# Last attention body of a conv, attention and expert pipeline: expert chunks placed beside the second LayerNorm and the router, and the last image stored by chunks

**Trace summary.** One profiled execution on the slowest core, in us unless ns is written; L12 is line 12 of the kernel. 1 busy time (PEld: TensorE's weight loads), 2 busy tenths in 40 slices (PEclk: granted clock), 3 DMA queues, 4 the chain that ended last, 5 costly groups with the idle time before them and its releaser, 6 DMA issues.

```text
span 784.4 us, 17364 instructions
## 1 busy us (share of the span) xinstructions
PE 663.3 (85%) x7032; PEld 405.9 (52%) x7032; DVE 500.4 (64%) x1178; ACT 422.3 (54%) x761; POOL 242.9 (31%) x382
## 2 busy tenths in 40 slices
PE   0666797799889997899889997999889988994795
PEld 0444565465556565556556555656546555553342
DVE  6655346775678567866677576865777567355653
ACT  1233463665476656565566546566556547554442
POOL 1133433332350524243252325152343235122000
PEclk9985699899999999999999999999999999996698
DMA  6450205020501214120510232120511000100011
GB/s 180 89 127 1 45 6 126 1 41 6 120 11 43 44 37 96 42 45 3 130 29 15 46 78 53 42 46 7 125 42 29 18 7 2 42 2 1 15 28 41
DMA packets 6511, 36.48 MB, mean 47 GB/s; under 512 B 1248, under 2 KB 1824, under 8 KB 5536
## 3 DMA queue, kind: packets, MB, share of 16 engines
q1 hardware_dynamic: 5152, 28.96, 16.6%
q0 software_dynamic: 1280, 6.42, 3.5%
HBM read 21.19 MB, written 6.42 MB: 35 GB/s over the span
## 4 chain that ended last, share of the span: by engine, by line
PE 59%; DVE 16%; ACT 13%; issue 4%; POOL 4%; DMA 2%; SPq 0%; DVEq 0%; ACTq 0%; POOLq 0%
PE pz L1297 9%; PE py L1281 6%; PE pc L1281 5%; PE pt L1156 5%; PE pc L1110 4%; PE pc L1144 4%; PE pt L1071 4%; ACT split L565 4%; ACT hid L607 3%; PE pb L1207 2%; PE pc L1318 2%; ACT L607 2%; PE pt L1247 2%; PE pb L1318 2%; DVE ss L830 2%
## 5 line engine op out<-in xcount | busy, mean ns | idle before, releaser
L607 ACT ACTIVATE hid<-pz 128x392 f32<-128x392 f32 x256 | 122.7, 503 | 71.4 <-PE pz L1297 69.1
L1297 PE MATMUL pz<-split,w 128*128 128x392 f16 x512 | 129.7, 340 | 23.2 <-ACT hid L607 14.7
L457 POOL TENSOR_TENSOR split_tok<-xln,split_tok 98x512 f16<-98x512 f32 x64 | 78.3, 1249 | 125.1 <-ACT split_tok L556 125.1
L980 DVE TENSOR_TENSOR hg<-pb,hid 128x392 f32<-128x392 f32 x128 | 72.1, 564 | 41.2 <-PE pb L1318 25.0
L980 DVE TENSOR_TENSOR hg<-pc,hid 128x392 f32<-128x392 f32 x128 | 71.9, 561 | 36.0 <-ACT hid L607 23.7
L438 POOL TENSOR_TENSOR xp<-xf,xp 64x784 f16<-64x784 f32 x30 | 48.1, 1634 | 146.2 <-ACT xp L514 146.2
L1297 PEld LDWEIGHTS pz<-split,w 128*128 128x128 f16 x512 | 35.6, 99 | 86.6 <-ACT hid L607 53.0
L575 ACT ACTIVATE expk<-pt 98x512 f32<-98x512 f32 x64 | 37.4, 596 | 54.8 <-PE pt L1156 54.8
L450 POOL TENSOR_TENSOR res<-res,cg 128x392 f32<-128x392 f32 x32 | 31.5, 1016 | 110.5 <-DVE cg L920 110.5
L1281 PE MATMUL pc<-hg,all 128*64 128x392 f32 x256 | 56.7, 522 | 9.0 <-DVE hg L980 9.0
L835 DVE TENSOR_TENSOR xln<-xc,root 98x504 f32<-98x504 f32 x64 | 48.8, 798 | 18.9 <-POOL root L477 18.6
(11 more groups left out here) (213 smaller groups left out, 1236.8 us busy)
## 6 DMA issues: line engine op xcount, KB each, us to landing
xf<-in_x SPq DMA_DIRECT2D x14, 784.0 KB, 8.2
res<-in_x SPq DMA_DIRECT2D x16, 392.0 KB, 11.4
out_y<-t POOLq DMA_DIRECT2D x16, 392.0 KB, 4.3
xs<-xp SPq DMA_DIRECT2D x8, 420.5 KB, 3.9
xs<-xp SPq DMA_DIRECT2D x8, 413.2 KB, 5.4
zsh<-zt SPq DMA_DIRECT2D x72, 12.7 KB
all<-in_pack SPq DMA_DIRECT2D x1, 907.5 KB, 10.0
xf<-in_x SPq DMA_DIRECT2D x2, 448.0 KB, 6.1
```

What stands on the lines that cost most here:

```text
L457: g.tensor_tensor(split_tok[:, t, C:P], xln[:, t, :], split_tok[:, t, 0:C], ALU.subtract).then_inc(done, 1)
L607: s.activation(hid[j % 4][:], pz[j % 2][:, 0:CK], ACT.Gelu, scale=1.0 / (TS * WS)).then_inc(h_act, 1)
L980: v.tensor_tensor(hg[j % 4][:], pw[j % 2][:, 0:CK], hid[j % 4][:], ALU.mult).then_inc(hg_ready, 1)
L1297: last = mm(pz[h][:, 0:CK], w1_16[:, part, p, :], split2[m.par][:, o:o + CK], start=(part == 0), stop=(part == 1))
```

**Timings so far.**

| | before |
|---|---|
| median of 3 runs | 786.2 us (785.23 to 789.5) |
| profiled execution's own time | 786.21 us |
| its span | 784.4 us |
| PE / DVE / ACT / POOL busy, whole span | 85% / 64% / 54% / 31% |
| granted TensorE clock, mean of the span | 0.944 |

**Task.**

```python
x = x + conv(gn(x))                   # conv3x3(x, w) * sigmoid(conv3x3(relu(conv3x3(x, se_w1)), se_w2))
t = tokens(x)                         # [8, 3136, 64]
t = t + attention(layernorm(t))       # k softmaxed over tokens; context = k^T v; out = (q @ context) @ W_out + b
t = t + moe(layernorm(t))
def moe(tokens):
    logits = tokens @ router_w.T
    rw, re = top_k(softmax(logits), 2)
    rw = rw / rw.sum(-1)
    out = tokens
    for e in range(8):
        h = gelu(tokens @ w1[e] + b1[e])
        out = out + combine[:, e:e+1] * (h @ w2[e] + b2[e])
    return out
```

**Modification.** In the bodies with c is None and a not None, that is in one body only, each of the three compute engines gets another order. Chunk 1 holds the attention's folding steps two steps earlier and the attention's output at its end. Chunk 2 comes behind the centring of the second LayerNorm: on VectorE the root chain stands before its step 2 and the four scalings before its steps 3 to 6; on ScalarE the four high parts stand before its steps 4 to 7. Chunk 3 comes behind the logits, with the router cut in six parts: the first ahead of it, the others before its steps 1, 3, 4, 5 and 6. The turn of the routing weights comes behind chunk 3. The store of the last image (B - 1) is issued a chunk at a time, each behind that chunk's addition, two transfers each. The other bodies keep their order; there the router's parts are called one after another.

```diff
@@ -72,6 +72,10 @@
 LN_CHAIN = 3 + 3 * NEWTON
 GN_CHAIN = 8 + 3 * NEWTON
 R_GAP = 12
+R_LOGITS = 4
+R_BEST = 9
+R_SECOND = 16
+R_SHARE = 18
 R_CHAIN = 20
 HG = NCK // 2
 XR = H // NCK
@@ -478,6 +482,17 @@
 
             def store(m):
 
+                if m.n == B - 1:
+
+                    for ck in range(NCK):
+                        pool.wait_ge(y_done, m.n * NCK + ck + 1)
+                        s = slice(ck * CK, (ck + 1) * CK)
+                        for h in range(2):
+                            g.dma_start(out[m.n].rearrange("c (s r) w -> s c (r w)", s=2)[h][:, s],
+                                        t2[m.par][h * C:(h + 1) * C, s]).then_inc(stored, 16)
+                    pool.wait_ge(stored, m.n * 32 + NCK * 32)
+                    return
+
                 pool.wait_ge(y_done, (m.n + 1) * NCK)
                 for h in range(2):
                     g.dma_start(out[m.n].rearrange("c (s r) w -> s c (r w)", s=2)[h],
@@ -620,26 +635,37 @@
                               6: when(a, lambda: ln_turn(a.n * 2, 0, split1, [3]))})
                 if a is not None:
                     exp_keys(a)
-                hidden(m, 1, {2 + k: when(c, split_image, c, k) for k in range(NCK)})
-                hidden(m, 2, {3: when(a, attention_out, a, first), 5: when(a, attention_out, a, last)})
+                drain = c is None and a is not None
+                if drain:
+                    hidden(m, 1, {7: lambda: attention_out(a, first)})
+                    attention_out(a, last)
+                else:
+                    hidden(m, 1, {2 + k: when(c, split_image, c, k) for k in range(NCK)})
+                    hidden(m, 2, {3: when(a, attention_out, a, first), 5: when(a, attention_out, a, last)})
                 if a is not None:
                     L = a.n * 2 + 1
                     ln_square(L, 1, range(NCK))
+                if drain:
+                    hidden(m, 2, {4 + k: (lambda k=k: ln_high(L, [k])) for k in range(NCK)})
                 if c is not None:
                     if a is None:
                         act.wait_ge(pool_ready, POOL_SETS)
                     se_relu(c, 0)
                     plane_high(c, 0)
-                if a is not None:
+                if a is not None and not drain:
                     ln_high(L, first)
                 if c is not None:
                     se_relu(c, 1)
-                if a is not None:
+                if a is not None and not drain:
                     ln_high(L, last)
                 if c is not None:
                     plane_high(c, 1)
                 if a is not None:
                     ln_turn(L, 1, split2[a.par], range(NCK))
+                    if drain:
+                        hidden(m, 3, {5: lambda: router_weights(a)})
+                        turn_weights(a)
+                        return
                     router_weights(a)
                 if c is not None:
                     for ck in range(NCK):
@@ -848,12 +874,9 @@
                 dve.wait_ge(ln_rooted, (c.n * 2 + k // HG + 1) * 4 * NEWTON)
                 ln_scale(c.n * 2, k)
 
-            def ln_attended(a):
+            def root_attended(a):
 
                 L = a.n * 2 + 1
-                for k in range(NCK):
-                    ln_sum(L, k)
-
                 step = Chain(dve, ln_chain, a.n * LN_CHAIN)
 
                 dve.wait_ge(ln_ss, (L + 1) * NCK)
@@ -861,10 +884,11 @@
                 root_guess(step, root[:], var[:], rt[:])
                 for _ in range(NEWTON):
                     root_newton(step, root[:], var[:], rt[:])
-                for k in range(NCK):
-
-                    dve.wait_ge(ln_lo, a.n * NCK + k + 1)
-                    ln_scale(L, k)
+
+            def scale_attended(a, k):
+
+                dve.wait_ge(ln_lo, a.n * NCK + k + 1)
+                ln_scale(a.n * 2 + 1, k)
 
             def key_range(a, chunks):
                 for i in chunks:
@@ -920,12 +944,17 @@
                 v.scalar_tensor_tensor(out=cg[ck % 2][:], in0=pconv[ck][:, 0:CK], scalar=1.0 / (XS * WS),
                                        in1=gate_sb[ck % 2][:], op0=ALU.mult, op1=ALU.mult).then_inc(conv_gated, 1)
 
-            def router(a):
-
+            m1, k1, m2, gap, r1, k2, r2 = (top[:, i, :] for i in range(7))
+            order = desc_sb.unsqueeze(1).to_broadcast([TL, NT, E])
+
+            def router_steps(a, done):
                 step = Chain(dve, r_chain, a.n * R_CHAIN)
-                m1, k1, m2, gap, r1, k2, r2 = (top[:, i, :] for i in range(7))
-                flat = "p t e -> p (t e)"
-                order = desc_sb.unsqueeze(1).to_broadcast([TL, NT, E])
+                step.k = done
+                return step
+
+            def router_first(a):
+
+                step = router_steps(a, 0)
                 for h in range(2):
 
                     dve.wait_ge(r_mm, a.n * 2 + h + 1)
@@ -933,24 +962,44 @@
                     ps = pt[h][0:TL, 0:NT // 2 * 2 * E].rearrange("p (t k) -> p t k", k=2 * E)
                     step(v.tensor_copy(lgl[:, t, :], ps[:, :, E:2 * E]))
                     step(v.tensor_tensor(lg[:, t, :], ps[:, :, 0:E], lgl[:, t, :], ALU.add))
+
+            def router_second(a):
+
+                step = router_steps(a, R_LOGITS)
                 step(v.tensor_reduce(m1, lg[:], AX.X, ALU.max))
                 step(v.tensor_tensor(oh1[:], lg[:], bc(m1, E), ALU.is_equal))
                 step(v.tensor_tensor(oh1[:], oh1[:], order, ALU.mult))
                 step(v.tensor_reduce(k1, oh1[:], AX.X, ALU.max))
                 step(v.tensor_tensor(oh1[:], oh1[:], bc(k1, E), ALU.is_equal))
+
+            def router_third(a):
+
+                step = router_steps(a, R_BEST)
+                flat = "p t e -> p (t e)"
                 step(v.scalar_tensor_tensor(out=lg2[:].rearrange(flat), in0=oh1[:].rearrange(flat), scalar=-BIG,
                                             in1=lg[:].rearrange(flat), op0=ALU.mult, op1=ALU.add))
                 step(v.tensor_reduce(m2, lg2[:], AX.X, ALU.max))
                 step(v.tensor_tensor(gap, m2, m1, ALU.subtract))
+
+            def router_fourth(a):
+
+                step = router_steps(a, R_GAP)
                 step(v.tensor_tensor(oh2[:], lg2[:], bc(m2, E), ALU.is_equal))
                 step(v.tensor_tensor(oh2[:], oh2[:], order, ALU.mult))
                 step(v.tensor_reduce(k2, oh2[:], AX.X, ALU.max))
                 step(v.tensor_tensor(oh2[:], oh2[:], bc(k2, E), ALU.is_equal))
 
+            def router_share(a):
+
+                step = router_steps(a, R_SECOND)
                 dve.wait_ge(r_weights, a.n * 2 + 2)
                 for oh, weight in ((oh1, r1), (oh2, r2)):
                     step(v.scalar_tensor_tensor(out=oh[:], in0=oh[:], scalar=CS, in1=bc(weight, E), op0=ALU.mult,
                                                 op1=ALU.mult))
+
+            def router_combine(a):
+
+                step = router_steps(a, R_SHARE)
                 step(v.tensor_tensor(lg[:], oh1[:], oh2[:], ALU.add))
                 twice = [TL, NT, 2, E]
                 step(v.tensor_copy(comb[:, :, 0:4:2, :], lg[:].unsqueeze(2).to_broadcast(twice)))
@@ -1007,16 +1056,39 @@
                         prepare_all()
                 if a is not None:
                     key_sum(a)
+                if c is None and a is not None:
+                    experts(m, 1, {1: lambda: context(a), 3: lambda: fold_query(a), 5: lambda: fold_out(a)})
+                    add_experts(m, 1)
+                    for k in range(NCK):
+                        ln_sum(a.n * 2 + 1, k)
+                    experts(m, 2, {2: lambda: root_attended(a),
+                                   **{3 + k: (lambda k=k: scale_attended(a, k)) for k in range(NCK)}})
+                    add_experts(m, 2)
+                    router_first(a)
+                    experts(m, 3, {1: lambda: router_second(a), 3: lambda: router_third(a),
+                                   4: lambda: router_fourth(a), 5: lambda: router_share(a),
+                                   6: lambda: router_combine(a)})
+                    add_experts(m, 3)
+                    return
                 experts(m, 1, {2: when(a, context, a), 4: when(a, fold_query, a), 7: when(a, fold_out, a)})
                 experts(m, 2, {2: lambda: add_experts(m, 1)})
                 add_experts(m, 2)
                 if a is not None:
-                    ln_attended(a)
+                    for k in range(NCK):
+                        ln_sum(a.n * 2 + 1, k)
+                    root_attended(a)
+                    for k in range(NCK):
+                        scale_attended(a, k)
                 if c is not None and a is not None:
                     split_planes(c, 0)
                     split_planes(c, 1)
                 if a is not None:
-                    router(a)
+                    router_first(a)
+                    router_second(a)
+                    router_third(a)
+                    router_fourth(a)
```

(25 more changed lines are left out.)

**Outcome.** The edit saved 1.4% of the run time.

| | before | changed |
|---|---|---|
| median | 787.33 us (785.23 to 789.5, 4 runs) | 776.11 us (775.62 to 776.85, 4 runs) |
| profiled execution's own time, span | 786.21 us, 784.4 us | 776.12 us, 774.3 us |
| mean granted TensorE clock | 0.944 | 0.955 |

The ratio is 0.9857, with a 95% interval of 0.9836 to 0.9877: about 11 us faster by the medians and 10.1 us by the two profiled executions, as the one of the kernel before lies 1.1 us under its median. 775.7 us was predicted, in a range of 771.5 to 781.

The account below looks back on a forecast made before the run. No engine was held full: the LayerNorm and router chains kept the experts waiting. Saving 8.2 us by the new order and about 2.3 us at the store gave 10.5 us off 786.2 us, so 775.7 us, range 771.5 to 781.

Parts of the forecast that it names:

- the whole 8.2 us up to the last body: From chunk 1 to the last body: 58.3 us before, 50.1 us after, 8.2 us less.
- Chunk 1 with attention's output, centring and squares: Last body with attention: chunk 1 keeps 9.1 us; attention output, GpSimd's residual (4.0 us), centring and squares about 7.
- Chunk 2 beside the LayerNorm: Second LayerNorm's stage: about 13 us, with VectorE's products, scalings, root and waits, and GpSimd's low parts behind them.
- Turns and logits: Between chunk 2 and chunk 3: the last turns and the logits take 4.5 us.
- Chunk 3 with the router: Router's stage: 15 us, from VectorE's 12.1 us of work plus waits for two ScalarE table loads.
- The turn of the weights: Behind chunk 3: turning the routing weights, no longer hidden, takes 1.5 us.
- the total of 50.1 us: Stretch from chunk 1 to the last body after the change: the stage estimates together make 50.1 us.
- the 10.5 us: Whole kernel: summed gain of 8.2 us up to the last body and about 2.3 us at the final store.
- The table loads: Inside chunk 3: two ScalarE loads of 1.3 us each, whose waits add to VectorE's 12.1 us.
- The store: Kernel's end, 8.5 us after the last matmul: a quarter of the data behind the last addition saves about 2.3 us.
- The way to no gain: Chunks 2 and 3: in-order stalls make both cost full length, plus table loads, 788 us; slower by over 0.5% 0.02.

**Why the prediction was right, and what it left out.**

**The main cause.** In the last body with attention the experts' chunks 2 and 3 used to wait while the LayerNorm and the router ran as chains through the other engines. TensorE was idle for 15.9 us between 702.8 and 741.9 us. The changed order runs chunk 2 beside the LayerNorm and chunk 3 beside the router; the stretch from chunk 1 to the last body fell from 58.6 to 49.9 us, of which 8.1 us were left at the last addition, and the store by chunks took another 2.6 us off the end. The whole is 776.1 us for 787.3. By the profile, with the whole store in each, the chunk beside the LayerNorm alone gave 5.6 us up to the last addition, the router inside the chunk alone 1.45 us, and both together 9.2 us; the store by chunks alone gave 2.5 us by the profile and 3.0 us by the times.

**Overlap and clock.** The prediction credited the whole 8.2 us up to the last body to overlap, with the clock mentioned (0.68 and 0.62 in the two stages) but with no term of its own. That step was incomplete. The long wait also let the clock fall: the kernel before ran at 1.2 GHz from about 710 to 737 us. With extra matmuls in all of TensorE's waits, the old order kept 2.4 GHz there and was 3.5 us faster, with no overlap added. If the two effects add, which no run shows, at least 4.6 of the 8.1 us are overlap and at most 3.5 us are the clock; where the share lies within these bounds stays open, as the changed kernel has itself three stretches of about 3 us at 1.2 GHz.

**The sum, term by term.** Chunk 1 with attention's output, centring and squares: 16.1 us forecast, 17.3 measured. Two waits that the forecast doesn't name stand here: the four copies of attention's output share two buffers, so ScalarE waits twice for GpSimd's residual addition, 0.40 and 0.41 us, and the centring waits for the last of the four copies, 0.59 us. In the changed kernel's timeline (the bracket is the idle time before, and who ended it):

```profile
694.65 0.59 ACT L598 ACTIVATE ao<-pt,all 128x392 f32<-128x392 f32 x1 [0.40 <-POOL t L469]
695.64 0.59 ACT L598 ACTIVATE ao<-pt,all 128x392 f32<-128x392 f32 x1 [0.41 <-POOL t L469]
696.37 1.96 PE L1143 MATMUL pt<-all,t 128*98 128x128 f32 x16 [0.59 <-ACT ao L598]
```

Chunk 2 beside the LayerNorm: about 13 forecast, 12.4 measured, with VectorE at 10.3 us of work. Turns and logits: 4.5 forecast, 4.6 measured. Chunk 3 with the router: 15 forecast, 14.3 measured, VectorE 11.6 us of work. The turn of the weights: 1.5 forecast, 1.5 measured. The errors of +1.2, -0.6, +0.1 and -0.7 us cancel, so it is luck that the total of 50.1 us stands so close to the 49.9 measured. It is luck too that the time lies only 0.4 us from the 775.7 forecast: the 10.5 us were taken from 786.2 us, the median of three runs, which a fourth run moved to 787.3, while the gain was 11.2 us by the medians and 10.1 us by the profiles. What held in both stages was to take VectorE's sum as the floor and to add 2 to 3 us of waits (10.3 and 12.4 us, 11.6 and 14.3 us).

**The table loads.** Two of them, at 1.3 us each, moved into chunk 3, and the forecast had them as the waits on top of VectorE's 12.1 us that make its 15 us. The waits came, the loads didn't make them. The timeline of ScalarE in the changed kernel:

```profile
721.74 1.00 ACT L622 ACTIVATE hid<-pz 128x392 f32<-128x392 f32 x2 [0.40 <-PE pz L1369]
722.76 1.28 ACT L605 ACT_TABLE_LOAD   x1
724.65 0.35 ACT L605 ACTIVATE top<-top 98x32 f32<-98x32 f32 x2 [0.60 <-DVE top L982]
725.01 1.28 ACT L622 ACT_TABLE_LOAD   x1
726.31 0.50 ACT L622 ACTIVATE hid<-pz 128x392 f32<-128x392 f32 x1
```

The first load ran while VectorE was still on the router's third part, and ScalarE waited another 0.60 us for it, so that load cost nothing. The second ran beside VectorE's fourth part, which ended at 726.9 us, behind the Gelu's start at 726.3. Neither set the pace: VectorE works from 719.8 to 731.4 us with no wait in the timeline. Of the 2.7 us that the stage has beyond VectorE's 11.6 us of work, 0.57 us are its wait for the chunk's first Gelu and 1.42 us its wait for TensorE's last product, which ran for the most part at 1.2 GHz and took 1.33 us, where the others of the chunk took 0.84 to 0.88:

```profile
731.43 1.33 PE L1353 MATMUL pc<-hg,all 128*64 128x392 f32 x4 [1.31 <-DVE hg L1029]
```

So a size close to the measured one stood on the wrong wait. The Trainium skill's page "ScalarE: Activation LUTs", in "What ACT_TABLE_LOAD costs", gives 1283 ns for the load and 1380 ns of drain for every switch; the 1.28 us is what this trace shows, while the drain isn't in it: the load begins 0.02 us after the Gelu and the next Gelu follows it by 0.02 us. The measurement decides: a switch took 1.3 us of ScalarE's time here.

**What was given back.** The last body took 34.1 us to its last addition for 33.5: the clock was at 0.50 from about 732 to 735 us, where it starts. The prediction had no such term. With only the router moved into chunk 3 the last body took 1.2 us more, of a 2.7 us gain ahead of it; there the clock was at 0.50 from 735 us until past the last body's first Gelu at 740.1 us.

**The store.** 2.3 us forecast for having only a quarter of the data behind the last addition, 2.6 measured. Each last transfer lands in 2.1 to 2.3 us for 3.5 to 5.1. The Trainium skill's page "DMA: Bandwidth & Descriptors", in "Anatomy of one DMA — SWDGE (gpsimd) path", has a fixed part of about 2.0 us and a rest by size; by its fit a 98 KB transfer takes 2.2 us, an estimate from that page, and the trace's 2.2 us agrees. For 392 KB, the size before, the same fit gives 2.9 us, an estimate too, and there the trace has 3.5 and 5.1 us for two transfers in flight together; the measurement decides.

**The way to no gain** in the prediction was that each engine takes its list in order, so that a late part of the chain stops the chunk and a late step of the chunk stops the chain, and both cost their full length: 788 us. Such waits were there, but small: TensorE idled 2.5 us in the 12.4 us stage and 3.8 us in the 14.3 us stage. The parts stand where their inputs are ready, and TensorE has a hidden layer and a spreading product ahead of VectorE's multiply, so for most of each stage VectorE's work and not the order was the limit: it shows no wait from 702.1 to 711.2 us and from 719.8 to 731.4 us.

**What to carry to other kernels.**

Price an interleaved stage by the sum of the fullest engine's work in it, chain and chunk together, and add 2 to 3 us for waits, the size that both stages of this kernel had; check that sum against the time of the chain alone. When a stage has long TensorE waits, price the clock separately, as it slows the matmuls behind the wait as well: in this kernel keeping the clock up in the old order was worth 3.5 us, beside the 8.1 us of the changed order. Added matmuls of no use in the old order measure it, if they stand in every wait; with the gaps at the turns and ahead of the logits left open, 1.2 us at most, they gave 2.2 us. In a drain at the end of a kernel, store each piece as it is done, so that only the last piece's landing is behind the last addition.

**What the runs showed of the hardware.**

The clock's fall and rise are not tied to the order of the code alone: one order ran from the end of chunk 3 into the last body at 0.62 in one profile and at 1.00 in another (731.0 to 735.5 us in both), and the first took 1.0 us more up to the last addition. In the kernel before, the clock stayed low from 715.3 to 732.8 us, while TensorE worked 9.6 of 17.5 us in pieces, and rose between 736 and 738 us, after it had worked without a gap from 732.8 us on. With 40 added matmuls ahead of the turns, of which the first came at 707.2 us, it held until about 716.6 us and then fell, though TensorE had been idle only for 1.2 and 1.0 us at a time. With added matmuls in every wait it didn't fall at all between 710 and 732 us.
